# A fused two-layer transformer on one core: routing two pairs ahead with all slots spread by ScalarE, and the attention's softmax turned first

## The chip, the cores and the metric

One Trainium2 chip, one of its NeuronCores. The metric is device time in microseconds of one execution. The kernel before took 2513.49 us, the median of three runs (2512.38 to 2513.7).

## What is computed

The reference is a two-layer network on x of shape (32, 256, 128). Each layer is an attention block and an expert block, with shift, scale and gate from a conditioning vector. The change lies in two parts of layer 0.

The attention of layer 0, for each of 32 batches and 8 heads of 16 channels:

```python
scores = jnp.where(causal, jnp.einsum('bhqd,bhkd->bhqk', q, k) * scale, -jnp.inf)
out = jnp.einsum('bhqk,bhkd->bhqd', softmax(scores), v)
geo = qp[..., :, None] * kp[..., None, :]
geo_out = jnp.einsum('bhqk,bhkd->bhqd', softmax(where(causal, geo, -inf)), v)
out = out + head_scales[None, :, None, None] * (geo_out - out)
out = out.transpose(0, 2, 1, 3).reshape(b, t, c) @ Wo.T
```

The routing of layer 0, for 8192 tokens, 32 experts, 4 choices, 64 places an expert:

```python
scores = jax.nn.sigmoid(X @ gate_w.T)
_, idx = jax.lax.top_k(scores + bias[None, :], K)
onehot = (eid[:, None] == jnp.arange(E)[None, :])
pos = cumsum(onehot, axis=0) - 1          # at each token's own expert
valid = pos < C
```

## The kernel before

The program is a row of phases with a barrier between them: setup, load, attention, routing, experts, then projection, delta rule, mixing, ffn and combination of layer 1. Within a phase each engine runs its own list of instructions in order, written out by hand in the blocks `tensor`, `vector`, `scalar`, `gpsimd` and `sync`; semaphores (`wait_ge`, `then_inc`) are the only thing that ties the lists together. So the order of the calls in a block is the order of the work on that engine, and a wait holds everything behind it in that block.

**Attention** (`attention_phase`, lines 523 to 928) loops over 32 batches. The heads are in two groups of four. For each batch TensorE projects queries and keys (`front_qk`, L583) and values (`front_v`), makes the geometric rows (`front_geo`, L602 to L607), scores each group into three banks of PSUM (`scores`, L621 and L625), and weighs the values of a group by both turned softmaxes (`weigh`, L637); `mix` (L644) applies the output weights one batch later. VectorE reads the maxima of the scores (`read_max`, L769), ScalarE takes the exponentials (L674, L680, L688), VectorE turns them, so that keys lie on partitions (`turn_geo`, L789 and L791; `turn_att`, L781), turns the weighed output back (`turn_out`, L797) and makes the factors that normalise it (`coefs`, a reciprocal L802 and a multiply L805). GpSimd combines the two outputs by these factors (`combine`, L857, L864), adds the rope's halves (L872, L878), spreads values and queries onto block diagonals (L852) and makes the geometric products (`geo`, L898 to L911). `front_extremes` (the scans L749, L750) and `front_cols` (L756, L761) prepare the geometric softmax of the next batch, `turn_mixed` (L812) and `add` (L817) end the batch before. `weigh(b, gr)` waits for `att_turned` and `geo_turned` of its group.

**Routing** (`route_phase`, lines 953 to 1271) loops over 8 pairs of 512-token chunks. TensorE centres a pair into the two banks `mid` (L1042), ScalarE squares it (L1097), TensorE makes the variance (L1046), VectorE the inverse root and the normed rows (`norm`, L1160 to L1188), ScalarE scales and shifts them (`modulate`, L1103), TensorE makes the logits (L1052) and turns the rows into the same banks `mid` (L1055), ScalarE takes the sigmoid (L1110) and copies the rows (L1116), after which `mid` is free for the next pair. VectorE chooses four experts a token (`choose`, L1193 to L1220: the one-hot L1204, mask L1212, gates L1214), TensorE counts them (L1064, L1066), VectorE ranks (`rank`), which gives each of the 32 choices of a partition a slot of 64. The slots are then spread into rows of 128 columns, `by_slot`: 20 of the 32 by ScalarE (a square of slot minus column each, L1124, and one wide Relu of 1 minus that, L1128), 12 by VectorE (compares, L1238). GpSimd multiplies the one-hot by 1, by the row number and by the tile number into `by_expert` (L1267 to L1269), and TensorE adds 32 products of the two into `slots_ps` (`add_slots`, L1075). SyncE writes the rows out.

The loops of TensorE and ScalarE in routing run one pair ahead of the choosing:

```python
for i in range(0, LAST + 1):
    copy_rows(i)
    if i < LAST:
        squares(i + 1)
    if i > 0:
        spread(i - 1)
    if i < LAST:
        modulate(i + 1)
        scores(i + 1)
spread(LAST)
```

Of the kernel before, what the change touches and what calls it, by code (L numbers as in the profile page):

```python
# [522 lines left out]
def attention_phase(nc, dram, g):  # L523
# [3 lines left out]
    with Scope(nc, "attn") as s:  # L527
# [49 lines left out]
        def _(pe):  # L577
# [71 lines left out]
            for b in range(B):  # L649
# [67 lines left out]
        def _(dve):  # L717
# [103 lines left out]
            front_v(0)  # L821
            front_extremes(0)
            front_cols(0, 0)
            for b in range(B):
                par = b % 2
                read_max(b, 0)
                if b > 0:
                    turn_mixed(b - 1)
                if b + 1 < B:
                    front_qk(b + 1)  # L830
                turn_geo(b, 0)
                read_max(b, 1)
                turn_att(b, 0)
# [11 lines left out]
                coefs(b)  # L845
# [107 lines left out]
def route_phase(nc, dram, g):  # L953
# [3 lines left out]

    SIDE = PAR * TILES
    CHOICES = SIDE * K0
    BY_ACT = 5 * K0  # L960
    LAST = NCH // PAR - 1
    WIDTH = (SIDE + 1) * E0
    with Scope(nc, "route") as s:
# [15 lines left out]
        rows = s.sb("rows", [128, SIDE, ROW])  # L979
        score = s.sb("score", [128, SIDE, E0])  # L980
# [4 lines left out]
        onehot = s.sb("onehot", [128, SIDE, K0, E0], BF16)  # L985
        two = s.sb("two", [128, SIDE, 2, E0], BF16)
        mask = s.sb("mask", [128, SIDE + 1, E0], BF16)
        by_expert = s.sb("by_expert", [128, 3, CHOICES, E0], BF16)
# [7 lines left out]
        off = s.sb("off", [128, BY_ACT, CAP], BF16)  # L996
# [6 lines left out]
        c = s.sems("w_in zeroed consts cleared zero_out rows_out centered squared var var_turned v guess newton inv unit modulated"  # L1003
                   " logits turned score rows_read route mask placed counted owned slot spread off by_act by_dve slots_added"
                   " slots_done held tail")
        block = s.block()
# [4 lines left out]
        chunk = lambda i, par: bass.ds(i * (PAR * CH) + par * CH, CH)  # L1011
        half = lambda par: slice(par * CH, (par + 1) * CH)
# [3 lines left out]
        def _(sp):  # L1016
# [9 lines left out]
            for i in range(0, LAST + 1):  # L1026
                sp.wait_ge(c.rows_read, i + 1)
                sp.wait_ge(c.route, STEPS * (i + 1))
                sp.dma_start(g.rows[pair(i), :].rearrange("(r p) c -> p r c", p=128), rows[:, :, :]).then_inc(c.rows_out, 16)
            sp.wait_ge(c.rows_out, 16 * (LAST + 1))  # L1030
# [3 lines left out]
        def _(pe):  # L1034
# [14 lines left out]
            def score_and_turn(i):  # L1049
                pe.wait_ge(c.modulated, i + 1)  # L1050
                for j in range(SIDE):
# [18 lines left out]
            def add_slots(i):  # L1070
                pe.wait_ge(c.by_act, i + 1)
                pe.wait_ge(c.by_dve, i + 1)
                pe.wait_ge(c.spread, 3 * (i + 1))
                for n in range(CHOICES):
                    last = nc.tensor.matmul(slots_ps[:, 0:3 * E0], by_slot[:, n, :], by_expert[:, :, n, :], start=False, stop=False)  # L1075
                last.then_inc(c.slots_added, 1)

            norm(0)
            score_and_turn(0)
            for i in range(0, LAST + 1):  # L1080
                if i < LAST:
                    norm(i + 1)
# [3 lines left out]
                if i < LAST:  # L1086
                    score_and_turn(i + 1)
# [5 lines left out]
        def _(act):  # L1093
# [13 lines left out]
            def scores(i):  # L1107
                act.wait_ge(c.logits, i + 1)
                act.wait_ge(c.route, STEPS * i)
                nc.scalar.activation(score[:, :, :].rearrange("p j e -> p (j e)"), logits[:, 0:SIDE * E0], ACT.Sigmoid)\  # L1110
                    .then_inc(c.score, 1)

            def copy_rows(i):
                act.wait_ge(c.turned, i + 1)
                act.wait_ge(c.rows_out, 16 * i)
                nc.scalar.activation(rows[:, :, 0:D], mid[:, :].rearrange("p (j c) -> p j c", c=D), ACT.Copy).then_inc(c.rows_read, 1)  # L1116

            def spread(i):
                act.wait_ge(c.cleared, 2)
                act.wait_ge(c.slot, i + 1)  # L1120
                if i > 0:
                    act.wait_ge(c.by_act, i)
                for n in range(BY_ACT):
# [4 lines left out]
                nc.scalar.activation(by_slot[:, 0:BY_ACT, :], off[:, :, :], ACT.Relu, scale=-1.0, bias=g.t("ones")[:, 0:1])\  # L1128
                    .then_inc(c.by_act, 1)
# [1979 lines left out]
```

## Time and profile before

| what | us |
|---|---|
| median of three runs | 2513.49 |
| the profiled execution | 2512.12 |
| its span, first to last instruction | 2510.3 |
| window of attention (116 to 767 us) | 651 |
| window of routing (768 to 979 us) | 211 |
| busy in the span: TensorE, VectorE, ScalarE, GpSimd | 1904.3, 1795.3, 1319.7, 1408.5 |
| mean granted TensorE clock, share of 2.4 GHz | 0.856 |

In the profile PE is TensorE, PEld its weight loads, DVE VectorE, ACT ScalarE, POOL GpSimd. A row of a timeline gives the start and the length in us of an instruction, or of a run of equal ones ("x8"); a bracket at its end gives how long the engine idled before it and which instruction ended the wait. Instructions of one engine that follow without a wait overlap by some 0.07 us, so the distance between two starts is a little less than a length. L637 is line 637 of the kernel before; the change moves lines of routing by some 3 to 10.

### The profile page before, as it was taken

The numbers are of one execution on the slowest core, as the hardware profiler recorded it, in microseconds if no ns is written. First come the engines' busy times: TensorE is split into PE (matmuls) and PEld (weight loads), VectorE is DVE, ScalarE is ACT, GpSimd is POOL, SyncE is SP. The second block draws the span as 40 slices with busy tenths as digits, with TensorE's granted clock in tenths as the row PEclk, the third lists the DMA queues.
The fourth block names the chain that finished last, engine by engine and source line by source line (L and its number), as shares of the span: only waits on it lengthen the run. The fifth ranks groups of instructions, "written<-read, shape, count | busy, mean of one in ns | idle before, by whom it ended". The sixth has DMA issues, their size and how long they took to land. (4 is left out here: it accounts for less than half of the span.)

```text
span 2510.3 us, 39111 instructions
## 1 busy us (share of the span) xinstructions
PE 1904.3 (76%) x10570; PEld 1528.9 (61%) x10570; DVE 1795.3 (72%) x5297; ACT 1319.7 (53%) x3086; POOL 1408.5 (56%) x1313
## 2 busy tenths in 40 slices
PE   4689999999985664947666388888885881799984
PEld 3567777777763442424544166767675771799983
DVE  5688888888885895427888677877784772455546
ACT  3555665566651555217565167676762651555541
POOL 2277776677761123744555478888882566344440
PEclk8699999999996565967777699999996665899997
DMA  3000000000003102332110000000003111222217
GB/s 101 19 1 1 1 1 1 1 1 1 1 1 149 32 22 59 45 65 69 33 51 9 0 1 1 1 1 1 1 1 148 40 47 57 64 66 65 64 45 201
DMA packets 103382, 92.12 MB, mean 37 GB/s; under 512 B 11712, under 2 KB 93760, under 8 KB 102464
## 3 DMA queue, kind: packets, MB, share of 16 engines
q1 hardware_dynamic: 80128, 63.13, 8.2%
q0 software_dynamic: 14592, 22.30, 3.4%
q10 hardware_dynamic: 8448, 4.20, 0.6%
q8 instruction: 90, 1.47, 0.2%
q14 instruction: 124, 1.02, 0.1%
HBM read 46.61 MB, written 42.98 MB: 36 GB/s over the span
## 5 line engine op out<-in xcount | busy, mean ns | idle before, releaser
L637 PE MATMUL attn_out<-attn_turned,attn_v_diag 128*128 128x512 f32 (+7 forms) x1024 | 266.4, 413 | 45.0 <-DVE attn_turned L781 45.0
L674 ACT ACTIVATE attn_p_geo<-attn_kp_wide,attn_geo_cols 128x32 f32<-128x32 f32 (+6 forms) x448 | 179.9, 501 | 203.1 <-DVE attn_geo_cols L761 203.1
L637 PEld LDWEIGHTS attn_out<-attn_turned,attn_v_diag 128*128 128x128 f32 x1024 | 178.9, 191 | 144.1 <-issue 112.1
L2197 POOL TENSOR_TENSOR delta_A<-delta_A,delta_sW 128x256 f32<-128x256 f32 x256 | 186.2, 727 | 97.1 <-ACT delta_sW L2077 72.6
L2800 POOL DMA_INDIRECT choice_rows<-ffn_y,ffn_xg x136 | 130.2, 958 | 170.7 <-DVE ffn_y L2907 167.2
L2014 PE MATMUL delta_u<-delta_v_own,tables_sb 128*128 128x256 f32 x512 | 160.0, 395 | 76.4 <-ACT delta_v_own L2066 76.4
L2143 DVE TENSOR_TENSOR delta_u<-delta_u,xT 128x256 f32<-128x256 f32 x256 | 153.5, 600 | 80.8 <-PE delta_u L2018 74.1
L2077 ACT ACTIVATE delta_sW<-delta_W,tables_sb 128x256 f32<-128x256 f32 x256 | 128.9, 504 | 142.5 <-issue 121.0
L2206 POOL TENSOR_TENSOR delta_m<-delta_A,qT 128x1024 f32<-128x1024 f32 x64 | 183.7, 2870 | 5.0
L625 PE MATMUL attn_score<-attn_k,attn_q_diag 128*128 128x256 f32 (+3 forms) x1024 | 183.4, 316 | 0.0
L2066 ACT ACTIVATE delta_v_own<-xnT,tables_sb 128x256 f32<-128x256 f32 x256 | 176.7, 728 | 0.0
L2018 PE MATMUL delta_u<-delta_m,tables_sb 128*128 128x256 f32 x512 | 165.5, 405 | 8.6 <-DVE delta_m L2136 3.0
L688 ACT ACTIVATE attn_p_att<-attn_score,attn_mx 128x224 f32<-128x224 f32 (+7 forms) x512 | 146.0, 408 | 48.3 <-DVE attn_mx L769 48.3
L625 PEld LDWEIGHTS attn_score<-attn_k,attn_q_diag 128*128 128x128 f32 x1024 | 157.6, 192 | 12.7
L2014 PEld LDWEIGHTS delta_u<-delta_v_own,tables_sb 128*128 128x128 f32 x512 | 97.3, 195 | 103.0 <-ACT delta_v_own L2066 74.2
L2757 POOL DMA_INDIRECT rows<-mix_rows,mix_slot x128 | 125.5, 980 | 56.2 <-DMA rows<-mix_rows,mix_slot 41.6
L2026 PEld LDWEIGHTS delta_out<-delta_m,tables_sb 128*128 128x128 f32 x1024 | 134.9, 195 | 21.9 <-issue 10.8
L2026 PE MATMUL delta_out<-delta_m,tables_sb 128*128 128x128 f32 x1024 | 140.0, 281 | 5.3 <-POOL delta_m L2206 5.2
L2156 DVE TENSOR_TENSOR delta_W<-delta_W,delta_u 128x128 f32<-128x128 f32 x512 | 133.6, 281 | 4.5
L852 POOL TENSOR_TENSOR attn_q_diag<-attn_q,tables_sb 128x1024 f32<-128x1024 f32 x64 | 120.2, 1899 | 0.0
L2136 DVE TENSOR_TENSOR delta_m<-delta_W,delta_b 128x256 f32<-128x256 f32 x256 | 106.8, 417 | 14.0 <-ACT delta_b L2058 0.7
L2899 DVE TENSOR_TENSOR ffn_hid<-ffn_sg,ffn_val 128x384 f32<-128x384 f32 x136 | 75.3, 553 | 57.8 <-PE ffn_val L2823 57.8
(377 smaller groups left out, 5266.2 us busy)
## 6 DMA issues: line engine op xcount, KB each, us to landing
ffn_xg<-rows SPq DMA_DIRECT2D x136, 66.0 KB, 1.8
acc<-route_zero SPq DMA_DIRECT2D x10, 832.0 KB
proj_rows<-acc SPq DMA_DIRECT2D x32, 256.0 KB, 4.2
comb_rows<-choice_rows SPq DMA_DIRECT2D x32, 256.0 KB
rows<-route_rows SPq DMA_DIRECT2D x8, 640.0 KB
load_rows<-in_x SPq DMA_DIRECT2D x16, 256.0 KB, 4.4
x_kept<-xT SPq DMA_DIRECT2D x16, 256.0 KB, 2.1
out<-comb_done ACTq DMA_DIRECT2D x16, 256.0 KB
```

Of the source, the lines that this page charges most:

```text
L625: last = nc.tensor.matmul(score[bank][:, c:c + size], q_diag[:, gr, n], kk[:, par, 0:size], start=False, stop=n == here[-1])
L637: last = nc.tensor.matmul(out[:, :, SLOT * n:T], v_diag[:, gr, n], turned[:, :, gr, n * T + SLOT * n:(n + 1) * T], start=n == 0, stop=n == ...
L674: nc.scalar.activation(p_geo[:, gr, EARLY_OFF[n]:EARLY_OFF[n + 1]], kp_wide[:, par, gr, 0:n, :].rearrange("p n i -> p (n i)"), ACT.Exp, sc ...
L688: last = nc.scalar.activation(p_att[:, gr, ROW_OFF[n]:ROW_OFF[n + 1]], score[at][:, c:c + SLOT * (n + 1)], ACT.Exp, bias=mx[:, gr, n:n + 1])
L2014: nc.tensor.matmul(corrections(h, pp % 2), g.t("same_head"), moving, start=True, stop=False)
L2018: nc.tensor.matmul(corrections(h, pp % 2), g.t("same_head"), m1[:, h].rearrange("p t d b -> p (t d b)"), start=False, stop=True).then_inc( ...
L2026: last = nc.tensor.matmul(out_ps[parity][:, 0:QUAD * B], g.t(f"give{d}"), m3[:, parity, :, d, :], start=d == 0, stop=d == DH1 - 1)
L2066: ins = nc.scalar.activation(v_own[:, group % 2, d], by_token(g.vT, first, GT), ACT.Copy, scale=g.t("less_own")[:, d:d + 1])
L2143: nc.vector.tensor_tensor(changes(h, pp % 2), corrections(h, pp % 2).rearrange("p (t d b) -> p t d b", t=2, d=DH1), key, ALU.mult).then_in ...
L2156: nc.vector.tensor_tensor(W[:, t % 4, :, some(h)], W[:, (t - 1) % 4, :, some(h)], changes(h, pp % 2)[:, n], ALU.subtract).then_inc(by_half ...
L2197: nc.gpsimd.tensor_tensor(A[:, t % 8], A[:, (t - 1) % 8], sW[:, t % 4], ALU.add).then_inc(k.A, 1)
L2206: nc.gpsimd.tensor_tensor(m3[:, t // QUAD % 2], sums, query, ALU.mult).then_inc(k.m3, 1)
```

## The change

In attention, VectorE's list is written in another order and three calls of TensorE's list move. The body of the batch loop, before and after (`front_v(b)` for batch b itself now, not for the next):

```diff
 read_max(b, 0)
 if b > 0:
-    turn_mixed(b - 1)
+    coefs(b - 1)
+front_v(b)
 if b + 1 < B:
     front_qk(b + 1)
+turn_att(b, 0)
 turn_geo(b, 0)
 read_max(b, 1)
-turn_att(b, 0)
+if b > 0:
+    turn_mixed(b - 1)
+turn_geo(b, 1)
+turn_att(b, 1)
 if b > 0:
     add(b - 1)
-turn_geo(b, 1)
-turn_att(b, 1)
 if b + 1 < B:
     front_extremes(b + 1)
-    front_v(b + 1)
 turn_out(b, 0)
 if b + 1 < B:
     front_cols(b + 1, 1 - par)
 turn_out(b, 1)
-coefs(b)
```

TensorE's list:

```diff
 scores(b, par, 1)
-if b > 0:
-    mix(b - 1)
 if b + 1 < B:
     front_geo(b + 1, 1 - par)
 weigh(b, 0)
+if b > 0:
+    mix(b - 1)
+weigh(b, 1)
 if b + 1 < B:
     front_v(b + 1)
-weigh(b, 1)
```

In routing, the first two pairs are normed, scored and copied ahead of the loop, and the loop does this for pair i + 2. `rows`, `score` and `by_expert` are doubled. VectorE writes its one-hot straight into the first third of `by_expert`, GpSimd makes the other two thirds only. ScalarE spreads all 32 choices. The core of it:

```diff
-                nc.scalar.activation(by_slot[:, 0:BY_ACT, :], off[:, :, :], ACT.Relu, scale=-1.0, bias=g.t("ones")[:, 0:1])\
-                    .then_inc(c.by_act, 1)
-
-            squares(0)
-            modulate(0)
-            scores(0)
+                nc.scalar.activation(by_slot[:, :, :], off[:, :, :], ACT.Relu, scale=-1.0, bias=g.t("ones")[:, 0:1])\
+                    .then_inc(c.by_slot, 1)
+
+            for i in range(2):
+                squares(i)
+                modulate(i)
+                scores(i)
+                copy_rows(i)
             for i in range(0, LAST + 1):
-                copy_rows(i)
-                if i < LAST:
-                    squares(i + 1)
+                if i + 2 <= LAST:
+                    squares(i + 2)
                 if i > 0:
                     spread(i - 1)
-                if i < LAST:
-                    modulate(i + 1)
-                    scores(i + 1)
+                if i + 2 <= LAST:
+                    modulate(i + 2)
+                    scores(i + 2)
+                    copy_rows(i + 2)
             spread(LAST)
...
-                dve.wait_ge(c.slot, i + 1)
-                dve.wait_ge(c.slots_added, i)
-                for n in range(BY_ACT, CHOICES):
-                    last = nc.vector.tensor_scalar(by_slot[:, n, :], iota[:, :], slot[:, n:n + 1], None, ALU.is_equal)
-                last.then_inc(c.by_dve, 1)
...
             for i in range(0, LAST + 1):
-                pool.wait_ge(c.slots_added, i)
+                if i > 1:
+                    pool.wait_ge(c.slots_added, i - 1)
                 pool.wait_ge(c.route, STEPS * i + MASKED - 2)
-                nc.gpsimd.tensor_tensor(by_expert[:, 0], flat, wide(g.t("ones")[:, 0:1, None]), ALU.mult).then_inc(c.spread, 1)
```

TensorE's loop is likewise `norm(i + 2)`, `count(i)`, `add_slots(i - 1)`, `score_and_turn(i + 2)`, VectorE's is `choose(i)`, `norm(i + 2)`, `rank(i)`.

VectorE in attention, where one batch passes into the next (names of tiles carry `attn_`). Before:

```order
L749 SCALAR_TENSOR_TENSOR attn_run_max<-attn_geo_rows 128x256
L750 SCALAR_TENSOR_TENSOR attn_run_min<-attn_geo_rows 128x256
L743 STREAM_TRANSPOSE attn_v_rows<-attn_v_out 128x256
L797 STREAM_TRANSPOSE attn_oT<-attn_out 128x512
L756 TENSOR_TENSOR attn_geo_rows<-attn_run_max,attn_run_min 128x256
L761 STREAM_TRANSPOSE attn_geo_cols<-attn_geo_rows 128x512
L797 STREAM_TRANSPOSE attn_oT<-attn_out 128x512
L802 RECIPROCAL attn_coef<-attn_oT 128x32
L805 TENSOR_TENSOR attn_coef<-attn_coef,attn_share 128x32
L769 TENSOR_REDUCE attn_mx<-attn_score 128x2 x4
L812 STREAM_TRANSPOSE attn_ao<-attn_aoT 128x256
L732 TENSOR_TENSOR attn_tq<-attn_q_rows,tables_sb 128x512
```

After:

```order
L817 SCALAR_TENSOR_TENSOR xT<-attn_v_out,mod,xT 128x256
L749 SCALAR_TENSOR_TENSOR attn_run_max<-attn_geo_rows 128x256
L750 SCALAR_TENSOR_TENSOR attn_run_min<-attn_geo_rows 128x256
L797 STREAM_TRANSPOSE attn_oT<-attn_out 128x512
L756 TENSOR_TENSOR attn_geo_rows<-attn_run_max,attn_run_min 128x256
L761 STREAM_TRANSPOSE attn_geo_cols<-attn_geo_rows 128x512
L797 STREAM_TRANSPOSE attn_oT<-attn_out 128x512
L769 TENSOR_REDUCE attn_mx<-attn_score 128x2 x4
L802 RECIPROCAL attn_coef<-attn_oT 128x32
L805 TENSOR_TENSOR attn_coef<-attn_coef,attn_share 128x32
L743 STREAM_TRANSPOSE attn_v_rows<-attn_v_out 128x256
L732 TENSOR_TENSOR attn_tq<-attn_q_rows,tables_sb 128x512
```

The factors `attn_coef` (L802, L805) stand behind the four maxima instead of ahead of them, the turned values L743 moved from behind the scans to behind the factors, and `attn_ao` (L812) and the geometric turns no longer stand right behind the rope products.

TensorE in attention, at the weighing, the difference (rows with + are new at this place):

```order
 L637 MATMUL attn_out<-attn_turned,attn_v_diag 128x2x64
 L637 MATMUL attn_out<-attn_turned,attn_v_diag 128x2x32
+L644 MATMUL attn_v_out<-attn_ao,attn_wo 128x256
+L637 MATMUL attn_out<-attn_turned,attn_v_diag 128x512
+L637 MATMUL attn_out<-attn_turned,attn_v_diag 128x2x224
+L637 MATMUL attn_out<-attn_turned,attn_v_diag 128x2x192
+L637 MATMUL attn_out<-attn_turned,attn_v_diag 128x2x160
+L637 MATMUL attn_out<-attn_turned,attn_v_diag 128x2x128
+L637 MATMUL attn_out<-attn_turned,attn_v_diag 128x2x96
+L637 MATMUL attn_out<-attn_turned,attn_v_diag 128x2x64
+L637 MATMUL attn_out<-attn_turned,attn_v_diag 128x2x32
 L583 MATMUL attn_v_out<-xnT,attn_w 128x256
```

Between the two weighings stands now the output product of the batch before, and the projection of the values comes behind the second.

ScalarE in routing, one pair in the middle. Before:

```order
L1097 ACTIVATE route_sq<-route_mid 128x1024
L1124 ACTIVATE route_off<-route_iota,route_slot 128x128 x20
L1128 ACTIVATE route_by_slot<-route_off,tables_sb 128x2560
L1103 ACTIVATE xnT<-route_unit,mod 128x256 x4
L1110 ACTIVATE route_score<-route_logits 128x256
L1116 ACTIVATE route_rows<-route_mid 128x8x128
```

After:

```order
L1100 ACTIVATE route_sq<-route_mid 128x1024
L1128 ACTIVATE route_off<-route_iota,route_slot 128x128 x32
L1132 ACTIVATE route_by_slot<-route_off,tables_sb 128x4096
L1106 ACTIVATE xnT<-route_unit,mod 128x256 x4
L1114 ACTIVATE route_score<-route_logits 128x256
L1121 ACTIVATE route_rows<-route_mid 128x8x128
```

The order within a pair is the same; the spread is of 32 instead of 20 slots, and belongs to a pair one further back.

## Rows read from the trace of the kernel before

**Rows 1.** Windows: us, busy of PE, PEld, DVE, ACT, POOL (x), PEclk, DMA, GB/s
```profile
116.00:767.00 651.00, 595.35 (x2944) 459.39 (x2944) 556.43 (x1698) 377.68 (x1121) 446.83 (x416) 0.99 0.00 1
768.00:979.00 211.00, 122.09 (x586) 80.41 (x586) 173.19 (x549) 103.51 (x225) 48.18 (x24) 0.61 0.18 67
```

**Rows 2.** Timeline of TensorE, one batch of attention (start us, us, ...)
```profile
440.06 4.11 PE L637 MATMUL attn_out<-attn_turned,attn_v_diag 128*128 128x512 f32 x16
...
445.30 1.26 PE L625 MATMUL attn_score<-attn_k,attn_q_diag 128*128 128x192 f32 x8
...
455.33 4.18 PE L637 MATMUL attn_out<-attn_turned,attn_v_diag 128*128 128x512 f32 x16 [1.37 <-DVE attn_turned L781]
459.34 0.65 PE L583 MATMUL attn_v_out<-xnT,attn_w 128*128 128x256 f32 x2
...
475.10 4.18 PE L637 MATMUL attn_out<-attn_turned,attn_v_diag 128*128 128x512 f32 x16 [1.38 <-DVE attn_turned L781]
```

**Rows 3.** Timeline of VectorE, the same stretch
```profile
444.27 0.72 DVE L797 STREAM_TRANSPOSE attn_oT<-attn_out 128x512 f32<-128x512 f32 x1 [1.47 <-PE attn_out L637]
445.09 0.35 DVE L802 RECIPROCAL attn_coef<-attn_oT 128x32 f32<-128x32 f32 x1
...
446.43 1.67 DVE L769 TENSOR_REDUCE attn_mx<-attn_score 128x2 f32<-128x512 f32 x4
448.49 0.45 DVE L812 STREAM_TRANSPOSE attn_ao<-attn_aoT 128x256 f32<-128x256 f32 x1 [0.38 <-POOL attn_aoT L864]
...
450.03 1.45 DVE L789 STREAM_TRANSPOSE attn_turned<-attn_p_geo 128x32 f32<-128x32 f32 x7
...
451.73 1.64 DVE L769 TENSOR_REDUCE attn_mx<-attn_score 128x2 f32<-128x512 f32 x4
453.30 1.77 DVE L781 STREAM_TRANSPOSE attn_turned<-attn_p_att 128x32 f32<-128x32 f32 x8
...
458.74 0.65 DVE L749 TENSOR_TENSOR_SCAN attn_run_max<-attn_geo_rows 128x256 f32<-128x256 f32 x1
...
460.03 0.45 DVE L743 STREAM_TRANSPOSE attn_v_rows<-attn_v_out 128x256 f32<-128x256 f32 x1
```

**Rows 4.** Instructions of one tile, attn_coef (ns min/median/max)
```profile
L805 DVE TENSOR_TENSOR attn_coef<-attn_coef,attn_share x32: 191/1025/1103, 149.3 to 762.7; 128x32 f32<-128x32 f32 x32
```

**Rows 5.** Timeline of GpSimd, the same stretch as rows 2
```profile
445.19 1.27 POOL L911 TENSOR_TENSOR attn_geo_own<-attn_geo_own,tables_sb 128x512 f32<-128x512 f32 x1
...
452.95 3.75 POOL L852 TENSOR_TENSOR attn_q_diag<-attn_q,tables_sb 128x1024 f32<-128x1024 f32 x2
```

**Rows 6.** Timeline of ScalarE, routing
```profile
845.17 1.02 ACT L1097 ACTIVATE route_sq<-route_mid 128x1024 f32<-128x1024 f32 x1 [3.87 <-PE route_mid L1042]
846.09 5.93 ACT L1124 ACTIVATE route_off<-route_iota,route_slot 128x128 bf16<-128x128 bf16 x20
852.06 2.43 ACT L1128 ACTIVATE route_by_slot<-route_off,tables_sb 128x2560 bf16<-128x2560 bf16 x1
856.43 2.08 ACT L1103 ACTIVATE xnT<-route_unit,mod 128x256 f32<-128x256 f32 x4 [1.94 <-DVE route_unit L1188]
...
863.97 1.02 ACT L1116 ACTIVATE route_rows<-route_mid 128x1024 f32<-128x1024 f32 x1 [1.38 <-PE route_mid L1055]
868.87 1.02 ACT L1097 ACTIVATE route_sq<-route_mid 128x1024 f32<-128x1024 f32 x1 [3.87 <-PE route_mid L1042]
...
936.73 1.02 ACT L1097 ACTIVATE route_sq<-route_mid 128x1024 f32<-128x1024 f32 x1 [3.87 <-PE route_mid L1042]
...
972.75 2.43 ACT L1128 ACTIVATE route_by_slot<-route_off,tables_sb 128x2560 bf16<-128x2560 bf16 x1
```

**Rows 7.** Timeline of TensorE, routing
```profile
854.54 2.74 PE L1075 MATMUL route_slots_ps<-route_by_expert,route_by_slot 128*128 128x96 bf16 x32 [3.75 <-ACT route_by_slot L1128]
```

**Rows 8.** Timeline of VectorE, routing
```profile
798.05 2.00 DVE L1214 TENSOR_TENSOR route_gates<-route_mask,route_score 128x256 f32<-128x256 bf16 x1
...
850.14 1.25 DVE L1160 STREAM_TRANSPOSE route_turned_var<-route_var 128x1024 f32<-128x1024 f32 x1 [1.76 <-PE route_var L1046]
```

More of the change, by code:

```diff
@@ L844, in _ @@
                 turn_out(b, 1)
-                coefs(b)
+            coefs(B - 1)
             turn_mixed(B - 1)
@@ L978, in route_phase @@
         inv = s.sb("inv", [128, PAR * CH])
[L979 to L980 removed]
+        rows = s.sb("rows", [128, 2, SIDE, ROW])
+        score = s.sb("score", [128, 2, SIDE, E0])
         biased = s.sb("biased", [128, SIDE, E0])
@@ L1002, in route_phase @@
         logits, counts, slots_ps = s.ps("logits"), s.ps("counts"), s.ps("slots_ps")
-        c = s.sems("w_in zeroed consts cleared zero_out rows_out centered squared var var_turned v guess newton inv unit modulated"
-                   " logits turned score rows_read route mask placed counted owned slot spread off by_act by_dve slots_added"
+        c = s.sems("w_in zeroed consts cleared zero_out centered squared var var_turned v guess newton inv unit modulated"
+                   " logits turned score rows_read route mask placed counted owned slot spread off by_slot slots_added"
                    " slots_done held tail")
+        rows_out = [s.sems("rows_out", n).rows_out for n in range(2)]
         block = s.block()
@@ L1028, in _ @@
                 sp.wait_ge(c.route, STEPS * (i + 1))
-                sp.dma_start(g.rows[pair(i), :].rearrange("(r p) c -> p r c", p=128), rows[:, :, :]).then_inc(c.rows_out, 16)
-            sp.wait_ge(c.rows_out, 16 * (LAST + 1))
+                sp.dma_start(g.rows[pair(i), :].rearrange("(r p) c -> p r c", p=128), rows[:, i % 2, :, :])\
+                    .then_inc(rows_out[i % 2], 16)
+            for done in rows_out:
+                sp.wait_ge(done, 16 * (LAST + 1) // 2)
             sp.wait_ge(c.zero_out, 16 * 11)
@@ L1070, in add_slots @@
             def add_slots(i):
-                pe.wait_ge(c.by_act, i + 1)
-                pe.wait_ge(c.by_dve, i + 1)
-                pe.wait_ge(c.spread, 3 * (i + 1))
+                pe.wait_ge(c.by_slot, i + 1)
+                pe.wait_ge(c.spread, 2 * (i + 1))
                 for n in range(CHOICES):
-                    last = nc.tensor.matmul(slots_ps[:, 0:3 * E0], by_slot[:, n, :], by_expert[:, :, n, :], start=False, stop=False)
+                    last = nc.tensor.matmul(slots_ps[:, 0:3 * E0], by_slot[:, n, :], by_expert[:, i % 2, :, n, :], start=False, stop=False)
                 last.then_inc(c.slots_added, 1)
-            norm(0)
-            score_and_turn(0)
+            for i in range(2):
+                norm(i)
+                score_and_turn(i)
             for i in range(0, LAST + 1):
-                if i < LAST:
-                    norm(i + 1)
+                if i + 2 <= LAST:
+                    norm(i + 2)
                 count(i)
@@ L1120, in spread @@
                 act.wait_ge(c.slot, i + 1)
-                if i > 0:
-                    act.wait_ge(c.by_act, i)
-                for n in range(BY_ACT):
+                act.wait_ge(c.by_slot, i)
+                for n in range(CHOICES):
                     last = nc.scalar.activation(off[:, n, :], iota[:, :], ACT.Square, scale=-1.0, bias=slot[:, n:n + 1])
@@ L1217, in choose @@
                 then(nc.vector.reciprocal(total[:, :], total[:, :]))
-                dve.wait_ge(c.rows_out, 16 * i)
-                then(nc.vector.tensor_tensor(rows[:, :, D:ROW], gates[:, :, :], total[:, :, None].to_broadcast([128, SIDE, E0]), ALU.mult))
+                if i > 1:
+                    dve.wait_ge(rows_out[i % 2], 16 * (i // 2))
+                then(nc.vector.tensor_tensor(rows[:, i % 2, :, D:ROW], gates[:, :, :], total[:, :, None].to_broadcast([128, SIDE, E0]), ALU.mult))
                 then(nc.vector.tensor_copy(seen[:, :], total[:, 0:1]))
```

52 lines of the change are left out of this document (29 added, 23 removed).

## Prediction

> **What bounds the kernel now.** I read the windows of the two phases that the change touches, then the timeline of each engine over one period of each phase. The rest of the kernel is not touched and keeps its time.
>
> Attention is 651 us of the span [rows 1]: TensorE is busy 595, VectorE 556, at a granted clock of 0.99. In the timeline of TensorE a batch is 19.77 us long (455.33 to 475.10), and TensorE idles once in it, 1.37 us before the weighing of group 0, until VectorE has turned the softmax [rows 2]. VectorE idles 1.47 us before it turns the output of group 1, until TensorE has weighed it [rows 3]. So the two wait for each other in a ring: both weighings and the value projection (8.4 us of TensorE), then everything VectorE does from that turn to the turned softmax of the next group 0 (10.8 us), then 0.26 us to TensorE (a turn ends at 453.30 + 1.77 = 455.07, the weighing starts at 455.33) [rows 2, 3].
>
> Routing is 211 us for 8 pairs, at a clock of 0.61 [rows 1]. The timeline of ScalarE shows the ring of one pair: squares to squares is 23.70 us (845.17 to 868.87), with three large waits in it, 3.87 for the centring, 1.94 for the normed rows of VectorE, 1.38 for the turned rows [rows 6]. The scores and rows of pair i + 1 can't start before its norm, the norm needs the bank that the rows of pair i leave: one chain, centring, squares, variance, norm, modulation, scores, turn, copy, centring. The spreading of slots (5.93 + 2.43 us) lies beside the variance and the norm. VectorE is not the bound: it waits 1.76 us for the variance [rows 8].
>
> **The change, part by part.**
>
> *Attention, the new ring.* TensorE now weighs group 1, projects the values, scores banks 0 and 1 of the next batch; VectorE may then read the maxima and runs without a wait to the turned softmax of group 1, for which the next weighing of group 1 waits. TensorE's part: from the weighing at 440.06 to the end of bank 1 at 446.56 is 6.50, plus 0.49 for the projection now behind it (its 0.65 less the overlap) = 6.99, plus 0.1 to VectorE [rows 2]. VectorE's part, by distances between starts [rows 3]: three of four maxima 1.0 (of 1.57); coefs 1.34, or 0.51 when its second instruction takes 0.19 instead of 1.02; the turned values 0.38; turned mix and both rope products 1.54; softmax of group 0 1.70; its geometric part 1.70; four maxima 1.57; geometric part of group 1 1.70; softmax 1.77. With the short coefs that is 11.87. Add 0.26 to TensorE: 6.99 + 0.10 + 11.87 + 0.26 = **19.22** for 19.77.
>
> *Why short coefs.* The coefs multiply took 1025 ns in the median batch and 191 in the shortest [rows 4]. In the batch shown it starts behind the reciprocal (445.09 + 0.35) and is over just when GpSimd's multiply is, at 446.46 [rows 3, 5]: it sat until that ended. In the new order the scans start right behind the turned softmax, about with the weighing; GpSimd's last geometric multiply ends 7.5 us behind the scans (458.74 less a batch of 19.77 is 438.97; from there to 446.46), and the coefs multiply starts 6.99 + 0.1 + 1.0 + 0.39 = 8.5 us behind the weighing: 1.0 us of distance, after which GpSimd waits for the coefs themselves. So I take 191 ns; the other end is 1025, which makes the ring 20.05. The Trainium skill, SBUF — State Buffer, "SBUF: two separate sides", says that a VectorE instruction with two SBUF inputs and a GpSimd one share a port pair by an exclusive lock held for the whole instruction; by that rule, as by these rows, the price hangs on who is running, not on the size.
>
> 31 periods times 0.55 are **-17 us**. The scans also need GpSimd idle; its queries end at 456.70, 2.04 us before the scans now [rows 3, 5], and about 1 us before them in the new order: no charge. The first batch and the last are laid out differently, +-2. Bounds: -20 to +9 (coefs at the long price: 31 x 0.28).
>
> *Routing, slots on ScalarE.* 12 more squares per pair: 20 take 5.93, so 0.297 each, 32 take 9.5. The wide Relu goes from 2560 to 4096 columns, which no row shows: 2.43 (nothing more) and 3.89 (in proportion) are the ends, and the slope from the 1024-column copy (1.02) to it gives 3.84, which I take. Spread is 13.4 instead of 8.4, +5.0. The cover beside it is 1.94 us of waiting for the norm [rows 6]; the rest, +3.1, is on the ring, because on ScalarE's queue the spread stands between the squares and the modulation of one pair. Behind it TensorE's 2.74 us of slot sums [rows 7] now outlast the modulation of 2.08 before the scores: +0.5. The ring is 23.7 + 3.6 = **27.3 us**. The page ScalarE: Activation LUTs, "What ACT_TABLE_LOAD costs", of the Trainium skill gives 280 ns + 0.833 ns per column with a pointer bias, 3.69 us as an estimate; by it the whole would be 8 x 0.15 = 1.2 us shorter. The page's length for 2560 columns, 2.41, is the row's.
>
> *What VectorE saves there* is 12 compares a pair. I cost it at nothing: the norm is behind the variance, not behind these. What it gets back is a lock. GpSimd's products now start right after the one-hot instead of under the compares, so mask and gates meet them in every pair as they did in the first, where the gates took 2.00 us [rows 8] for some 0.42 like the other instructions of 256 columns: about +3 us a pair for both. VectorE is busy 173.19 / 8 = 21.6 a pair with the compares [rows 1], so it has over 5 us of room in 27.3. Costed at nothing too; with that cover gone it would be 3 a pair. One GpSimd product of three per pair goes; it waits most of the time.
>
> *Two pairs ahead* removes nothing from the chain: centring still waits for the rows of the pair before, one at a time. Up to the squares of the fourth pair (845.17) no spread is exposed before or after: 0. From there to the squares of the eighth: before 91.6 us (936.73 less 845.17, which is 3.2 less than four rings of 23.7, since TensorE's clock is not 1.2 GHz all the time) [rows 1, 6], after 4 x 27.3 = 109.2, less up to 3.2 if the clock rises as often: **+16**. From the eighth squares to the last slots: before 975.18 - 936.73 = 38.4. After, four spreads are left instead of three: squares 0.9, spread 13.4, modulation to copied rows 8.6 + 0.5, then three spreads 40.2, 63.6 in all: **+25**. Routing: **+41**, bounds +28 (Relu at 2.43, 8 x 1.4 less, the clock as before) to +47.
>
> **Sum.** 41 - 17 = +24. On the profiled execution's 2512.1 us that is 2536.1; the median of the runs is 1.4 higher, so **2537 us**. A measurement of this kernel can tell about 0.2% (5 us) from no change.
>
> **The rivals.**
> *Coefs stay long* (GpSimd is still multiplying when they start). For: it happened in all but a few of 32 batches. Against: the 1.3 us of distance. Attention +9, total +50, 2563. Chance 0.08.
> *TensorE at 2.4 GHz in routing*, the one that ends on the other side, faster. Centring (3.9) and scores with turns (863.97 less 858.5 = 5.5) are 9.4 us of the ring [rows 6]; at twice the clock they give back some 4, the ring is 23.3: 3 early rings -12, then 93.2 against 91.6, a tail of 61 against 38.4, +12 in all, less 17 = 2508. It decides when routing adds less than 17 us, that is when nearly all of it runs at 2.4. Against: the mean is 0.61 now, and a ring of 27 us holds no more matmuls than one of 23.7. Chance 0.06, a third of it ending within 0.2%.
> *The pairs ahead do break the chain*, so that VectorE (21.6 of 23.7 busy) sets the pace: rings of some 20 us, 7 x -3.7 = -26, total 2471. Against: its wait of 1.76 for the variance and the order on ScalarE's queue. Chance 0.04.
> *The attention order brings nothing* (a wait that I missed takes the 0.55): +41, 2554. Chance 0.10, at the edge of the range.
>
> **How the numbers follow.** The forecast with its bounds (attention -20 to -10, routing +28 to +47) has 0.70, from 2521 to 2550. The rest is the rivals, and 0.02 for what I don't see. A range of **2519 to 2554** takes in the fourth rival and leaves out about 0.1 on either side. Faster: 0.04 + 0.04 + 0.01 = 0.09; same: 0.02 + 0.01 = 0.03; slower 0.88.
>
> **What would show it.** Right: batches 19.2 us apart, the coefs multiply at 191 ns, TensorE waiting before both weighings; in routing, squares 27.3 us apart from the fourth on, no wait between the Relu and the modulation, four spreads behind the last squares, gates at about 2 us. Wrong: rings under 25 us, a granted clock well above 0.61 in routing, batches at 19.7 or more.

## The result, and the profile after

| | before | after |
|---|---|---|
| median of 10 runs, us | 2513.59 (2510.61 to 2523.47) | 2528.87 (2524.65 to 2533.45) |
| span of the profiled execution, us | 2510.3 | 2526.8 |
| attention ends, first instruction of routing (TensorE) | 772.22 | 751.53 |
| from there to the end of routing's last TensorE instruction | 205.8 | 242.0 |
| from that end to the end of the span | 1532.2 | 1533.2 |

The ratio is 1.0055, with a 95% interval of 1.0042 to 1.0068: slower by 0.6%. The forecast was slower, 2537 us; the chip lost 15 us where 24 were forecast. In the spans it is 16.5: attention gives 20.7 back, routing takes 36.2, the untouched rest differs by 1.0.

The windows of the two phases (us, us of the stretch, busy of PE, PEld, DVE, ACT, POOL with counts, PEclk, DMA share, GB/s), moved with the phases, against [rows 1]:

```profile
116.00:747.00 631.00, 598.38 (x2944) 458.03 (x2944) 528.38 (x1698) 381.54 (x1121) 445.82 (x416) 0.99 0.00 1
747.00:994.00 247.00, 119.78 (x586) 81.60 (x586) 150.25 (x451) 141.32 (x321) 31.88 (x16) 0.60 0.16 57
```

In attention VectorE runs the same 1698 instructions in 528 us of busy time instead of 556: none was removed; they take 28 us less, nearly all of it in the factors' multiply below. In routing ScalarE is busy 38 us longer, VectorE 23 us shorter, and the clock is 0.60 for 0.61: what VectorE was relieved of did not come back as time.

*Attention.* The timeline of TensorE over one batch, against [rows 2]:

```profile
444.01 4.10 PE L637 MATMUL attn_out<-attn_turned,attn_v_diag 128*128 128x512 f32 x16
447.95 0.65 PE L644 MATMUL attn_v_out<-attn_ao,attn_wo 128*128 128x256 f32 x2
449.26 4.18 PE L637 MATMUL attn_out<-attn_turned,attn_v_diag 128*128 128x512 f32 x16 [0.66 <-DVE attn_turned L781]
453.28 0.65 PE L583 MATMUL attn_v_out<-xnT,attn_w 128*128 128x256 f32 x2
...
455.06 1.26 PE L625 MATMUL attn_score<-attn_k,attn_q_diag 128*128 128x192 f32 x8
...
468.37 1.10 PE L637 MATMUL attn_out<-attn_turned,attn_v_diag 128*128 128x512 f32 x2 [0.66 <-DVE attn_turned L781]
```

And VectorE's, against [rows 3]:

```profile
455.05 0.69 DVE L769 TENSOR_REDUCE attn_mx<-attn_score 128x2 f32<-128x512 f32 x1 [0.78 <-PE attn_score L625]
456.36 1.09 DVE L769 TENSOR_REDUCE attn_mx<-attn_score 128x2 f32<-128x384 f32 x3 [0.63 <-PE attn_score L625]
457.37 0.34 DVE L802 RECIPROCAL attn_coef<-attn_oT 128x32 f32<-128x32 f32 x1
457.74 0.19 DVE L805 TENSOR_TENSOR attn_coef<-attn_coef,attn_share 128x32 f32<-128x32 f32 x1
...
466.37 1.74 DVE L781 STREAM_TRANSPOSE attn_turned<-attn_p_att 128x32 f32<-128x32 f32 x8
```

The batch is 19.11 us (449.26 to 468.37), and the ring reads as the prediction drew it: 7.06 from the weighing of group 1 to the end of bank 1 (455.06 + 1.26), 0.04 until VectorE reads its maxima, 11.75 from there to the end of the turned softmax (466.37 + 1.74), 0.26 to the next weighing. The first weighing, at 444.01, has no wait. The factors' row, against [rows 4] (ns min/median/max), and GpSimd's timeline, against [rows 5]:

```profile
L805 DVE TENSOR_TENSOR attn_coef<-attn_coef,attn_share x32: 191/191/194, 151.8 to 742.0; 128x32 f32<-128x32 f32 x32
```

```profile
455.55 1.27 POOL L912 TENSOR_TENSOR attn_geo_own<-attn_geo_own,tables_sb 128x512 f32<-128x512 f32 x1
458.01 1.06 POOL L858 TENSOR_TENSOR attn_ow<-attn_oT,attn_coef 128x512 f32<-128x512 f32 x1 [1.19 <-DVE attn_coef L805]
```

GpSimd is done at 456.82; the multiply starts 0.92 us later and takes 191 ns in every batch.

*Routing.* ScalarE from the fourth squares on, against [rows 6]:

```profile
824.55 1.02 ACT L1100 ACTIVATE route_sq<-route_mid 128x1024 f32<-128x1024 f32 x1 [3.87 <-PE route_mid L1044]
825.47 9.43 ACT L1128 ACTIVATE route_off<-route_iota,route_slot 128x128 bf16<-128x128 bf16 x32
834.94 3.71 ACT L1132 ACTIVATE route_by_slot<-route_off,tables_sb 128x4096 bf16<-128x4096 bf16 x1
838.55 2.06 ACT L1106 ACTIVATE xnT<-route_unit,mod 128x256 f32<-128x256 f32 x4
...
851.20 1.02 ACT L1100 ACTIVATE route_sq<-route_mid 128x1024 f32<-128x1024 f32 x1 [3.55 <-PE route_mid L1044]
...
878.16 1.02 ACT L1100 ACTIVATE route_sq<-route_mid 128x1024 f32<-128x1024 f32 x1 [3.87 <-PE route_mid L1044]
...
900.94 1.02 ACT L1100 ACTIVATE route_sq<-route_mid 128x1024 f32<-128x1024 f32 x1 [2.07 <-PE route_mid L1044]
...
927.91 1.02 ACT L1100 ACTIVATE route_sq<-route_mid 128x1024 f32<-128x1024 f32 x1 [3.87 <-PE route_mid L1044]
...
986.98 3.71 ACT L1132 ACTIVATE route_by_slot<-route_off,tables_sb 128x4096 bf16<-128x4096 bf16 x1
```

The wait of 1.94 before the modulation is gone: VectorE's normed rows are ready at 835.77, the spread, 13.1 us, ends at 838.65. Rings are 26.65, 26.96, 22.78 and 26.97 us. The short one (878.16 to 900.94) is one in which TensorE ran faster, as the windows of the last three stretches show (columns as above):

```profile
851.20:878.16 26.96, 14.28 (x73) 10.08 (x73) 18.44 (x55) 17.43 (x40) 3.96 (x2) 0.62 0.10 30
878.16:900.94 22.78, 10.08 (x73) 7.35 (x73) 17.17 (x51) 17.43 (x40) 3.97 (x2) 0.78 0.02 5
900.94:927.91 26.97, 14.27 (x73) 10.08 (x73) 19.72 (x60) 17.44 (x40) 3.97 (x2) 0.64 0.14 45
```

The same 73 matmuls take 10.08 instead of 14.28, and the ring is 4.2 shorter. All of it fell on the chain: logits took 2.04 instead of 3.59, turned rows 1.07 for 1.95, centring 1.98 for 3.78, and ScalarE's three waits for them are 1.54, 0.85 and 1.80 shorter. The variance (1.98), which lies beside the spread, kept its length there. VectorE's instructions on the tile of the mask (ns min/median/max), against [rows 8]:

```profile
L1220 DVE TENSOR_TENSOR route_mask<-route_two x8: 1865/1865/1866, 793.1 to 968.7; 128x256 bf16<-128x256 bf16 x8
L1222 DVE TENSOR_TENSOR route_gates<-route_mask,route_score x8: 2002/2003/2006, 795.0 to 970.6; 128x256 f32<-128x256 bf16 x8
```

Both are long in all eight pairs. In the pair of 843.44 GpSimd's two products run from 843.10 to 847.06, and these two instructions, 843.44 to 847.34, beside them.

### The profile page after: what moved, and what is told of

Read it like the earlier page. It is cut to its first block and busy times, and to the rows that moved or that the text cites. A ratio compares the mean times of both kernels' runs of the same rounds, so it can differ in the third digit from the quotient of the medians.

```text
span 2526.8 us, 39093 instructions
## 1 busy us (share of the span) xinstructions
PE 1910.1 (76%) x10570; PEld 1535.3 (61%) x10570; DVE 1743.5 (69%) x5201; ACT 1362.4 (54%) x3182; POOL 1390.6 (55%) x1305
## 5 line engine op out<-in xcount | busy, mean ns | idle before, releaser
L637 PE MATMUL attn_out<-attn_turned,attn_v_diag 128*128 128x512 f32 (+7 forms) x1024 | 266.6, 414 | 22.2 <-DVE attn_turned L781 20.0
L2032 PEld LDWEIGHTS delta_out<-delta_m,tables_sb 128*128 128x128 f32 x1024 | 133.6, 194 | 21.9 <-issue 10.8
L769 DVE TENSOR_REDUCE attn_mx<-attn_score 128x2 f32<-128x512 f32 (+3 forms) x256 | 109.4, 477 | 43.5 <-PE attn_score L625 43.5
L1273 POOL TENSOR_TENSOR route_by_expert<-route_by_expert,tables_sb 128x1024 bf16<-128x1024 bf16 x8 | 16.7, 2081 | 196.3 <-DVE route_by_expert L1212 196.3
```

The lines of the kernel that those rows point to most:

```text
L637: last = nc.tensor.matmul(out[:, :, SLOT * n:T], v_diag[:, gr, n], turned[:, :, gr, n * T + SLOT * n:(n + 1) * T], start=n == 0, stop=n == ...
L2032: last = nc.tensor.matmul(out_ps[parity][:, 0:QUAD * B], g.t(f"give{d}"), m3[:, parity, :, d, :], start=d == 0, stop=d == DH1 - 1)
```

## The experiments

Each kernel was timed in rounds with the kernel before. The kernels of experiments 1, 3 and 4 form a table of four with the changed one; 2 splits the change the other way, 5 and 6 ask about attention, 7 and 8 about routing's chain. Behind routing no edit touches anything, and yet that stretch takes 1525.9 to 1535.2 us in the ten traces, so I go by the stretch that an edit touches wherever a few us matter.

### 1. The attention part alone

The two attention hunks of the change on the kernel before, routing left as it was.

```diff
 read_max(b, 0)
 if b > 0:
-    turn_mixed(b - 1)
+    coefs(b - 1)
+front_v(b)
...
 turn_out(b, 1)
-coefs(b)
```

> The attention part of the change alone, routing as before. Theory (the two parts are independent, and attention gives what its rings show): batches 19.11 us apart instead of 19.77, coefs multiply 191 ns, routing 205.8 us as before, total 2513.6 - 20.7 = 2493 us. Rival (the gain of attention needs something of the new routing, or is given back where routing starts): 2505 to 2514.

Measured: 2491.23 us (2481.33 to 2495.16), ratio 0.9904 (0.9879 to 0.9928), span 2489.1. Its factors' row shows that it runs as in the changed kernel:

```profile
L805 DVE TENSOR_TENSOR attn_coef<-attn_coef,attn_share x32: 191/193/193, 152.2 to 742.6; 128x32 f32<-128x32 f32 x32
```

Routing takes 204.4 there for 205.8. So this half of the change is a gain of 22 us by itself; what the whole loses is lost in routing.

### 2. The routing part alone

The changed kernel with attention written back to the old order.

```diff
 scores(b, par, 1)
+if b > 0:
+    mix(b - 1)
...
 weigh(b, 0)
-if b > 0:
-    mix(b - 1)
-weigh(b, 1)
 if b + 1 < B:
     front_v(b + 1)
+weigh(b, 1)
```

> The routing part alone, attention as before. Theory: routing 242 us instead of 205.8, squares about 27 us apart from the fourth on, total 2513.6 + 36 = 2550 us. Rival (TensorE's clock in routing hangs on when the phase starts, so that the 36 us are partly chance of this run): 2535 to 2542.

Measured: 2549.94 us (2544.97 to 2554.93), ratio 1.0146 (1.0121 to 1.0171), span 2543.2. The squares from the fourth on are 26.98, 26.58, 26.94 and 22.76 apart, and routing takes 239.9. The median is 36 above the kernel before: the two halves add up, -22 + 36 = +14 for +15.

### 3. All slots on ScalarE, one pair ahead

Experiment 1 with 32 slots on ScalarE and no compares; the order of the pairs, the tables and GpSimd's three products are the old ones.

```diff
-    BY_ACT = 5 * K0
+    BY_ACT = 8 * K0
...
-                for n in range(BY_ACT, CHOICES):
-                    last = nc.vector.tensor_scalar(by_slot[:, n, :], iota[:, :], slot[:, n:n + 1], None, ALU.is_equal)
-                last.then_inc(c.by_dve, 1)
```

> New attention, old routing one pair ahead, but all 32 slots spread by ScalarE and no compares on VectorE. Theory (ScalarE's spread is in the ring, VectorE's compares are not): rings of about 27 us from the third squares on instead of 23.7, each of the last spreads 13.3 us instead of 8.4, routing about +18 us on 205.8, total 2493 + 18 = 2511 us. Rival (VectorE's compares, 5.7 us a pair beside GpSimd, are worth as much as the longer spread costs): 2488 to 2498.

Measured: 2515.47 us (2508.88 to 2523.57, 12 runs), ratio 1.0003 (0.9988 to 1.0018), span 2515.4. ScalarE's timeline, one pair:

```profile
826.92 1.02 ACT L1097 ACTIVATE route_sq<-route_mid 128x1024 f32<-128x1024 f32 x1 [3.87 <-PE route_mid L1043]
827.85 9.44 ACT L1124 ACTIVATE route_off<-route_iota,route_slot 128x128 bf16<-128x128 bf16 x32
837.31 3.71 ACT L1128 ACTIVATE route_by_slot<-route_off,tables_sb 128x4096 bf16<-128x4096 bf16 x1
840.93 2.06 ACT L1103 ACTIVATE xnT<-route_unit,mod 128x256 f32<-128x256 f32 x4
...
853.90 1.02 ACT L1097 ACTIVATE route_sq<-route_mid 128x1024 f32<-128x1024 f32 x1 [3.87 <-PE route_mid L1043]
```

The ring is 26.98, as in the changed kernel, so it comes of the slots alone and not of the pairs ahead. The median is 24 us above experiment 1; in the traces routing takes 27.6 longer (232.1 for 204.4), and what lies ahead of it 1.6 less. Of the 27.6, 17.2 have gathered by the eighth squares (179.7 from the start of routing for 162.5) and 10.4 come in the tail, from there to the last slots (49.5 for 39.0).

### 4. Two pairs ahead, slots split as before

The changed kernel with 20 slots on ScalarE and 12 compares on VectorE.

```diff
-                for n in range(CHOICES):
+                for n in range(BY_ACT):
                     last = nc.scalar.activation(off[:, n, :], iota[:, :], ACT.Square, scale=-1.0, bias=slot[:, n:n + 1])
...
+                for n in range(BY_ACT, CHOICES):
+                    last = nc.vector.tensor_scalar(by_slot[:, n, :], iota[:, :], slot[:, n:n + 1], None, ALU.is_equal)
+                last.then_inc(c.by_dve, 1)
```

> New attention, new routing two pairs ahead with the doubled table, but the slots split 20 to 12 as before. Theory (two pairs ahead shorten no ring, since one pair of banks carries the chain, and only push one more pair of choosing and spreading behind the last squares): rings 23.7 us, four spreads left behind the last squares, routing +12 to +15 us, total 2506 us. Rival A (being ahead is free, the whole 36 us are ScalarE's slots): 2493. Rival B (being ahead helps once ScalarE isn't overloaded): under 2488.

Measured: 2505.07 us (2500.38 to 2508.54), ratio 0.9973 (0.9957 to 0.9989), span 2502.1: 14 above experiment 1. Its rings are 23.7 us but for one of 21.4. Routing takes 221.8, 17.4 more than in experiment 1: 3.1 of it up to the eighth squares (165.6 us from the start for 162.5), where experiment 1 had three shorter rings (21.8, 22.2, 21.4), and 14.3 in the tail behind them, 53.3 us instead of 39.0. ScalarE's timeline there:

```profile
934.44 5.94 ACT L1130 ACTIVATE route_off<-route_iota,route_slot 128x128 bf16<-128x128 bf16 x20
940.41 2.43 ACT L1134 ACTIVATE route_by_slot<-route_off,tables_sb 128x2560 bf16<-128x2560 bf16 x1
946.18 5.94 ACT L1130 ACTIVATE route_off<-route_iota,route_slot 128x128 bf16<-128x128 bf16 x20 [3.34 <-DVE route_slot L1245]
...
961.50 5.95 ACT L1130 ACTIVATE route_off<-route_iota,route_slot 128x128 bf16<-128x128 bf16 x20 [6.92 <-DVE route_slot L1245]
967.48 2.43 ACT L1134 ACTIVATE route_by_slot<-route_off,tables_sb 128x2560 bf16<-128x2560 bf16 x1
```

ScalarE waits here for VectorE, whose slots of the last two pairs are 15.3 us apart:

```profile
944.87 1.22 DVE L1245 TENSOR_REDUCE route_slot<-route_own 128x32 f32<-128x1024 f32 x1
...
952.90 1.86 DVE L1222 TENSOR_TENSOR route_mask<-route_two 128x256 bf16<-128x256 bf16 x1
954.80 2.00 DVE L1224 TENSOR_TENSOR route_gates<-route_mask,route_score 128x256 f32<-128x256 bf16 x1
...
960.20 1.22 DVE L1245 TENSOR_REDUCE route_slot<-route_own 128x32 f32<-128x1024 f32 x1
```

Going two ahead puts the last norm one pair earlier in the list, so one more choice and ranking of VectorE is left behind it with nothing beside it. That is the 14 us with the split slots. Some 3 us of that turn are the lock: GpSimd's products start right behind the one-hot here, as in the changed kernel, and mask and gates take 1.86 and 2.00 us beside them, for 0.29 and 0.43 in experiment 1, where the products come later and hold the compares instead (4.00 us at 931.13, 2.04 here). With all slots on ScalarE the tail goes by its spreads, 13.3 us apart (964.19 to 977.50 in the changed kernel), of which there is one more.

The table: neither 2491.2; slots alone +24; two ahead alone +14; both (the changed kernel) 2528.9, +38. The parts add up in the medians. In the traces' routing they do not: 204.4, +27.6, +17.4, and +37.6 for both. Part of this is which rings caught the faster clock, three in experiment 1 and one in each of the others. The rest is a term that the sum of parts misses: with all slots on ScalarE the long rings begin at the third squares in experiment 3 and at the fourth in the changed kernel, 3.3 us less, so that the lead adds 13.3 in the tail there and 10.0 in all.

### 5. The factors early again

Experiment 1 with the factors back behind the turned output, where they stood before: VectorE's ring between bank 1 and the softmax loses their two instructions, 0.5 us.

```diff
-                if b > 0:
-                    coefs(b - 1)
                 front_v(b)
...
                 turn_out(b, 1)
+                coefs(b)
```

> As e1 (new attention alone), but the coefs made right behind the turn of group 1's output, while GpSimd is in its geometric multiplies, and VectorE would next wait for the maxima's scores. Theory (the coefs multiply waits for GpSimd's running instruction, but here inside a wait that VectorE has anyway, and 0.5 us of coefs leave the ring): its multiply 0.8 to 1.1 us, batches 18.6 to 18.95 instead of 19.11, total 2475 to 2486 us, most likely 2485. Rival (a long coefs multiply costs wherever it stands): batches 19.4 and more, 2498 or more.

Measured: 2490.66 us (2488.40 to 2494.17), ratio 0.9902 (0.9887 to 0.9916), span 2488.9: the ratio of experiment 1, where 2475 to 2486 us was expected. A batch is 19.04 us: 0.07 less, not 0.5. The factors meet GpSimd's multiply again, but now off the ring, and something else holds VectorE on it:

```profile
L805 DVE TENSOR_TENSOR attn_coef<-attn_coef,attn_share x32: 191/760/828, 147.4 to 738.5; 128x32 f32<-128x32 f32 x32
```

```profile
455.44 0.69 DVE L732 TENSOR_TENSOR attn_tq<-attn_q_rows,tables_sb 128x512 f32<-128x512 f32 x1
456.30 0.69 DVE L736 TENSOR_TENSOR attn_tk<-attn_k_wide,tables_sb 128x512 f32<-128x512 f32 x1 [0.17 <-PE attn_k_wide L583]
456.91 1.78 DVE L781 STREAM_TRANSPOSE attn_turned<-attn_p_att 128x32 f32<-128x32 f32 x8
```

```profile
446.85 4.18 PE L637 MATMUL attn_out<-attn_turned,attn_v_diag 128*128 128x512 f32 x16 [0.59 <-DVE attn_turned L781]
...
455.17 1.03 PE L583 MATMUL attn_k_wide<-xnT,attn_w 128*128 128x256 f32 x4
```

The rope product waits for TensorE's projection of the keys. In the row of TensorE it ends at 456.20 (455.17 + 1.03), 9.35 us behind the weighing of group 1 (446.85); in the changed kernel it ends 9.35 behind it as well, and VectorE came to it at 9.54. TensorE's list is next as the bound, 0.1 us below the one removed. The expectation failed in its size for that reason.

### 6. GpSimd kept busy longer

Experiment 1 with one more multiply of 1024 columns on GpSimd behind the three geometric ones, into a tile that nothing reads. If the length of the factors' multiply hangs on who is running, it must come back.

```diff
+                pool.wait_ge(k.spared, b)
+                rope = g.t("rope")[:, None, :].to_broadcast([128, 2, 2 * T])
+                nc.gpsimd.tensor_tensor(spare[:, :, :], rope, rope, ALU.mult).then_inc(k.spared, 1)
```

> As e1, with one more multiply of 1024 columns (about 2 us) on GpSimd behind the three geometric ones, into a tile that nobody reads. Theory (an instruction of VectorE with two SBUF inputs is held until GpSimd's running one ends): the coefs multiply goes from 0.19 to 1.0 to 1.4 us, batches from 19.11 to 20.0 or 20.3, total about 2520 us. Rival (GpSimd only matters when somebody waits for its results, and it has over 1 us to spare at this place): the coefs multiply stays 0.19, batches under 19.3, total under 2498.

Measured: 2516.33 us (2508.10 to 2523.86, 12 runs), ratio 1.0000 (0.9988 to 1.0012), span 2509.0. A batch is 19.90 us. GpSimd's and VectorE's timelines:

```profile
448.24 1.89 POOL L917 TENSOR_TENSOR attn_spare<-tables_sb 128x1024 f32<-128x1024 f32 x1
450.26 1.06 POOL L859 TENSOR_TENSOR attn_ow<-attn_oT,attn_coef 128x512 f32<-128x512 f32 x1
```

```profile
449.20 0.98 DVE L806 TENSOR_TENSOR attn_coef<-attn_coef,attn_share 128x32 f32<-128x32 f32 x1
```

The multiply of 32 columns starts 0.96 into GpSimd's and ends with it, at 450.18 for 450.13. 0.79 us of it come back (0.98 us in the median batch for 0.19), and the whole gain of attention is gone: it ends at 772.38, for 772.22 before the change. The lock theory of the prediction stands, and is shown by adding the cause, not only by removing it.

### 7. The chain really cut

What two pairs ahead did not do: in experiment 1 TensorE turns its rows into the banks that held the variance instead of those of the centred values, so the next pair is centred as soon as VectorE has made `unit` of this one. TensorE's centring and ScalarE's squares stand earlier in their lists for it.

```diff
-            def norm(i):
-                pe.wait_ge(c.rows_read, i)
+            def center(i):
+                pe.wait_ge(c.unit, i)
...
-                    last = nc.tensor.transpose(mid[:, 128 * j:128 * j + 128], g.xnT[:, tile(i, j)], g.t("ident"))
+                    last = nc.tensor.transpose(var[:, 128 * j:128 * j + 128], g.xnT[:, tile(i, j)], g.t("ident"))
```

> New attention, old routing, but the rows are turned into the banks of the variance, and the next pair is centred as soon as VectorE has made its normed rows from mid. Theory (the one pair of banks that carries centred rows and then turned rows makes the ring of 23.7 us): rings of about 21 us, now set by VectorE with its compares, routing 206 - 14 = 192 us, total 2477 us. Rival (the ring is set by the length of the chain of one pair wherever its banks lie, or by VectorE already): rings 23.7, 2491.

Measured: 2482.28 us (2476.26 to 2485.09), ratio 0.9864 (0.9845 to 0.9883), span 2479.0. That is below experiment 5, timed beside it. But routing, 202.9 us, is only 1.5 shorter than in experiment 1, where 192 was expected. The rest of the gain lies where this edit touches nothing, 1.9 ahead of routing and 6.6 behind it, and is not explained here. From the fourth squares on the rings are 19.7, 27.3, 20.1 and 27.5 us. Their mean is 23.7, the ring before, where about 21 was expected: on average the banks alone shorten no ring. In the first long one, and before it, VectorE does not idle for 31 us (828.5 to 859.7), and in the middle stand:

```profile
845.97 0.19 DVE L1183 SCALAR_TENSOR_TENSOR route_root_t<-route_root_y 128x32 f32<-128x32 f32 x1
846.20 1.77 DVE L1186 TENSOR_TENSOR route_root_t<-route_root_t,route_root_v 128x32 f32<-128x32 f32 x1
848.01 1.82 DVE L1188 SCALAR_TENSOR_TENSOR route_root_y<-route_root_t,route_root_y 128x32 f32<-128x32 f32 x1
849.86 1.82 DVE L1183 SCALAR_TENSOR_TENSOR route_root_t<-route_root_y 128x32 f32<-128x32 f32 x1
851.71 0.19 DVE L1186 TENSOR_TENSOR route_root_t<-route_root_t,route_root_v 128x32 f32<-128x32 f32 x1
```

GpSimd's three products run from 846.03 to 851.63. Three steps of the root, 0.19 us each when alone, take 5.4 beside them, and three take 5.6 in the second long ring; in the short rings every step takes 0.19. With the chain cut VectorE is the bound, and the lock that the prediction costed at nothing is on its path.

### 8. The chain cut, and VectorE relieved

Experiment 7 with 24 slots on ScalarE and 8 compares.

```diff
-    BY_ACT = 5 * K0
+    BY_ACT = 6 * K0
```

> As e7, with 24 instead of 20 slots by ScalarE and 8 instead of 12 compares on VectorE. Theory (with the banks apart VectorE sets the ring where TensorE runs at the full clock, TensorE's matmuls where it doesn't, and ScalarE has room for 4 squares more): equal to e7 or up to 6 us faster, 2471 to 2479. Rival (ScalarE's spread sets the ring again, as in the change): 3 us or more slower than e7.

Measured: 2474.48 us (2474.32 to 2479.97), ratio 0.9843 (0.9828 to 0.9857), span 2472.5. Routing is 192.1 us, 12.3 below experiment 1 and 10.8 below experiment 7; rings average 20.2 from the third squares on. This is the fastest version: 1.6% below the kernel before, and by the two ratios (0.9843 / 1.0055) 2.1% below the changed one. Its window of routing:

```profile
751.00:943.00 192.00, 103.37 (x585) 68.77 (x584) 159.37 (x506) 116.28 (x257) 50.16 (x24) 0.68 0.19 70
```

VectorE is busy 83% of it, and the clock is 0.68 for 0.61. Four compares less do here what twelve less did not do in the changed kernel, since here VectorE sets the pace. No run has 24 slots on ScalarE with the banks as they were. By the rows I would expect no gain of it: the spread would be 9.95 us (7.10 + 2.85) instead of 8.36, within the 1.94 of cover, and VectorE waits for the variance there. But that is argued and not shown.

## Why the prediction was right

Its sign, its range and its main mechanisms held; its size was too high, 24 where the spans give 16.5: 3.7 of the 7.5 in attention, 4.8 in routing, less 1.0 in the phases behind. Step by step:

- **The attention ring**: 6.99 + 0.10 + 11.87 + 0.26 = 19.22 was forecast, 7.06 + 0.04 + 11.75 + 0.26 = 19.11 measured. The step mis-sized is VectorE's part, taken from distances between starts in another order. Where the ring before was described, TensorE's part of 8.4 us should read 8.6 (from 455.33 to the end of the second weighing); nothing was worked out from it. Over 31 periods the 0.11 is 3.4 us: -20.7 for -17, just past the end of -20 that I had set.
- **The short factors**: right in all 32 batches, and so was the reason (experiment 6). The distance behind GpSimd's end was 0.92 where the working had 1.0 (the 1.3 that the rival was weighed by was a slip). The rule of the Trainium skill, SBUF — State Buffer, "SBUF: two separate sides", that the lock is held for the whole of an instruction, agrees: the held multiply ended within 0.05 us of GpSimd's.
- **TensorE waiting before both weighings**: wrong. It waits 0.66 before that of group 1 and not before that of group 0. No term rested on it.
- **The slots on ScalarE**: the spread was forecast at 13.4, and is 9.43 + 3.71 = 13.1. The Relu took 3.71 where the slope gave 3.84; the 3.69 worked out from the formula of the Trainium skill (ScalarE: Activation LUTs, "What ACT_TABLE_LOAD costs"), an estimate, is nearer, and the row agrees with it. The ring is 26.97 for 27.3: the modulation starts 2.74 us later behind the squares than before (14.00 for 11.26), for 3.1 in the sum, and the wait for the logits is 0.54 longer, for 0.5.
- **The clock**: I took back the 3.2 us that the kernel before has in its last four rings, from two shorter ones (21.84 and 22.20). After there was one shorter ring, and it gave 4.2. That the two are near each other is luck: the same four rings of experiment 1, whose routing is that of the kernel before, gave 5.5. With the ring itself 0.33 less, four times, and another 0.3 in the first of them, this makes the stretch from the fourth squares to the eighth 103.4 us where 106 was forecast: +11.8 for +16.
- **Up to the fourth squares**: 72.96 us after (824.55 - 751.59), 72.89 before (845.17 - 772.28). Nothing, as forecast.
- **The tail**: 990.69 - 927.91 = 62.8 for 63.6, so +24.3 for +25.
- **VectorE's relief worth nothing, its lock worth nothing**: both right here. Mask and gates took 1.87 and 2.00 us, as forecast, and VectorE still waited 5.47 for the next variance (at 854.36). Experiments 7 and 8 show that either price falls due once the chain is shorter.
- **The rivals**: factors that stay long and an attention order that brings nothing are ruled out by experiment 1 and the row of 191 ns. TensorE's clock rose in one ring of four, to a mean of 0.78, not in nearly all of routing; in that ring it gave back 4.2 us, where the rival put some 4. That two pairs ahead break the chain is ruled out by experiment 4: three of its last four rings are 23.7.

The prediction put the tail down to ScalarE's spreads alone. That sum was right for the changed kernel; what it did not say is that the pair more in the tail costs as much, 14 us, with the slots split as before, through VectorE's list.

## What to carry to other kernels

Going further ahead left the ring as it was here, because it did not go round what links one turn to the next, a pair of PSUM banks, and it lengthened the drain by a whole turn of the engine that is last. Giving the rows other banks took that link away, but paid only once VectorE, next as the bound, was relieved as well: 1.5 us of routing alone, 12.3 with both. Move work to the engine that has room beside the chain: 12 slots filled 1.94 us of cover and put 3.3 on the ring, and 4 slots gained 11 once VectorE set the pace. The small VectorE instructions that took five to ten times their length here stood behind a GpSimd one; look for a place where GpSimd is idle, and check what comes next as the bound, since the second half microsecond gave 0.07.

## What the runs showed of the hardware that I had not expected

- The lock caught instructions of 32 to 1024 columns and of several kinds: 32 columns (0.19 us alone) took 1.77 to 1.82 behind a GpSimd product of 1.89, three in a row, each for one product; the mask took 1.86 for 0.29. Those that read PSUM were not held in the rows read here: the rope products took 0.65 and 0.67 and three maxima 1.09 beside GpSimd's multiplies.
- It works the other way too. In experiment 1 VectorE's product of 1024 columns at 926.93 took 2.91 us for 1.22, behind a GpSimd one, and GpSimd's next, at 928.72, took 2.88 for 1.90.
- Eight compares of bf16 took 5.03 or 5.04 us in three pairs of experiment 8 and 1.66 in the pairs between them, and twelve took 2.04 in experiment 4: with the lock, less work can take longer.
- The ring of attention through VectorE's list and the one through TensorE's projections are within 0.1 us of one another (9.54 and 9.45 us behind the weighing). So the next half microsecond off one of them was worth 0.07.
